# A four-layer convolution and LoRA kernel: where the ends of the downsampled rows are corrected, and how the last layer leaves the chip

**Trace summary.** The page is one execution under the profiler, slowest core; times in us unless marked ns, Lnnn a source line. Parts: engine busy times, 40 slices in busy tenths (PEclk is TensorE's granted clock), DMA queues, the critical chain, the costliest instruction groups (busy, mean ns, idle before and its releaser), DMA issues.

```text
span 1156.7 us, 47306 instructions
## 1 busy us (share of the span) xinstructions
PE 1101.9 (95%) x22032; PEld 796.1 (69%) x22032; DVE 539.2 (47%) x1157; ACT 332.1 (29%) x705; POOL 509.2 (44%) x380
## 2 busy tenths in 40 slices
PE   5899999999999999999999999999998999999997
PEld 4456777777766777777667777677676776776765
DVE  5774555344544444544444354544333354443343
ACT  2323333133332223223223223323221223222221
POOL 2536736345634544355353551465444243654300
PEclk9999999999999999999999999999999999999999
DMA  5455300010514000002124000003223000001011
GB/s 148 172 193 175 114 3 2 3 47 22 202 58 147 3 3 3 2 3 103 75 75 148 4 3 2 3 2 103 76 75 109 5 3 3 2 3 75 3 38 37
DMA packets 22307, 64.92 MB, mean 56 GB/s; under 512 B 4768, under 2 KB 5856, under 8 KB 17888
## 3 DMA queue, kind: packets, MB, share of 16 engines
q1 hardware_dynamic: 20576, 61.50, 14.8%
q10 hardware_dynamic: 1536, 0.40, 0.2%
HBM read 44.07 MB, written 17.83 MB: 54 GB/s over the span
## 4 chain that ended last, share of the span: by engine, by line
PE 76%; DVE 13%; issue 2%; DMA 2%; ACT 0%; DVEq 0%
PE bank_a L1554 14%; PE bank_b L1554 14%; PE bank_a L108 10%; PE bank_b L108 9%; PE bank_a L91 5%; DVE y L1248 4%; PE bank_b L91 2%; PE bank_b L67 2%; PE bank_a L67 2%; PE bank_b L79 2%; PE bank_a L79 2%; DVE y3t_lo L1303 2%; DMA out_x<-out_tile 2%; PE bank_b L1512 1%; PE bank_a L1512 1%
## 5 line engine op out<-in xcount | busy, mean ns | idle before, releaser
L1120 POOL TENSOR_TENSOR xs<-x,tab 128x512 f32<-128x512 f32 x96 | 112.4, 1179 | 418.1 <-DVE x L1317 418.1
L1107 POOL TENSOR_TENSOR sums<-raw 128x896 f32<-128x896 f32 x62 | 128.5, 2094 | 73.8 <-ACT raw L1158 73.8
L108 PE MATMUL bank_a<-y,wv 32*64 32x256 f32 x4096 | 119.9, 380 | 3.5 <-issue 3.5
L108 PE MATMUL bank_b<-y,wv 32*64 32x256 f32 x4096 | 115.5, 375 | 2.8 <-issue 2.8
L1554 PE MATMUL bank_b<-w_hi,y3t_hi 128*128 128x512 f32 x256 | 106.2, 415 | 6.7 <-DVE y3t_lo L1303 5.1
L1554 PE MATMUL bank_a<-w_hi,y3t_hi 128*128 128x512 f32 x256 | 106.5, 416 | 4.0 <-DVE y3t_lo L1303 3.4
L108 PEld LDWEIGHTS bank_a<-y,wv 32*64 32x64 f32 x4096 | 94.5, 132 | 21.9 <-issue 6.8
L108 PEld LDWEIGHTS bank_b<-y,wv 32*64 32x64 f32 x4096 | 94.0, 130 | 18.2 <-issue 4.1
L1554 PE MATMUL bank_a<-w_lo,y3t_hi 128*128 128x512 f32 x256 | 101.1, 395 | 0.0
L1554 PE MATMUL bank_b<-w_lo,y3t_hi 128*128 128x512 f32 x256 | 100.8, 394 | 0.0
L1136 POOL TENSOR_TENSOR x<-x,ob 128x512 f32<-128x512 f32 x64 | 80.0, 1285 | 0.0
(11 more groups left out here) (320 smaller groups left out, 1963.3 us busy)
## 6 DMA issues: line engine op xcount, KB each, us to landing
w_hi<-w_scratch SPq DMA_DIRECT2D x9, 1024.0 KB, 5.8
w_lo<-w_scratch SPq DMA_DIRECT2D x9, 1024.0 KB, 8.2
x_in<-in_x SPq DMA_DIRECT2D x32, 256.0 KB, 4.3
out_x<-out_tile SPq DMA_DIRECT2D x32, 256.0 KB, 2.3
w_raw<-in_w SPq DMA_DIRECT2D x3, 1024.0 KB, 8.7
w_scratch<-w_hi SPq DMA_DIRECT2D x3, 1024.0 KB, 4.1
w_scratch<-w_lo SPq DMA_DIRECT2D x3, 1024.0 KB, 7.9
w_raw<-w_scratch SPq DMA_DIRECT2D x2, 1024.0 KB, 9.5
```

The costliest lines, as they stand in the source:

```text
L108: last = pe.matmul(banks[b][2 * CH * h:2 * CH * (h + 1), HALF * u:HALF * (u + 1)], keep["wv"][rows, a, SPAN - q:SPAN - q + 2].rearrange("p ...
L1107: g_.tensor_tensor(sums[i][:], pairs[:, :, one[0], one[1]:one[1] + SPAN], pairs[:, :, other[0], other[1]:other[1] + SPAN], ALU.add).then_i ...
L1120: nc.gpsimd.tensor_tensor(xs[:, b, 1:LEN + 1], src[:, b], column(n, T_S, b).broadcast_to((P, LEN)), ALU.mult).then_inc(xs_ready, 1)
```

**Starting point.**

- measured, 3 runs: 1156.78 us median (1156.51 to 1156.8)
- the profiled execution: its time, its span: 1158.54 us, 1156.7 us
- granted TensorE clock, mean: 0.994 of full speed
- PE (TensorE matmul) busy: 1101.9 us, 95%
- PEld (weight loads, overlap PE) busy: 796.1 us, 69%
- DVE (VectorE) busy: 539.2 us, 47%
- POOL (GpSimd) busy: 509.2 us, 44%
- ACT (ScalarE) busy: 332.1 us, 29%
- chain that ended last: PE 76%, DVE 13%, issue 2%, DMA 2%
- PE idle ahead of L108 (`span_tiles`), released by "issue": 3.5 us (bank_a) and 2.8 us (bank_b)
- stores of the output, 32 of 256 KB, from issue to landing: 2.3 us median
- loads of `x_in`, 32 of 256 KB: 4.3 us
- reloads of kept weights, 9 of 1024 KB for each part: 5.8 us (hi), 8.2 us (lo)

**Reference program.**

```
for l in range(4):
    x = x + ffn_l(cond_l(x, cond_512))
# cond_l: four convolutions of 3 taps whose weights are scaled and normalised per sample from a style vector:
#   same -> upsample x2 and blur [1,3,3,1] -> same -> blur and downsample x2; 32 channels in and out
# ffn_l: y @ W_l (512x512) + bias + a low-rank part:
#   0: a fixed mixture of LoRAs; 1: top 2 of 8 experts, rank 16;
#   2: 16 LoRAs of rank 32 mixed by a gate, plus a shared one; 3: top 1 of 4 experts, rank 8
```

**Patch.** Five things are done together.

1. The correction of the two end positions is added into the PSUM banks of the span, in four VectorE adds of 128x4 ahead of the evacuation, where one add of 128x16 in `y3` came after all of it. Its table no longer carries the output scale, which the evacuation applies. `te` takes one operation where it took two.
2. In layers 0 and 2, edge_1 moves from behind `base(m, 0)` to just before the inner product and into a lin bank; edge_2 moves from behind `base(m, 1)` to just before the outer product.
3. VectorE makes the first low part of the transposed data between its two evacuations of conv0.
4. Layer 3's result is written into `x` and stored from there; GpSimd waits for these stores before it refills `x` in layer 0. Two `out_tile` buffers go.
5. Reloads of kept weights go as eight transfers of 256 KB, each issued when the one before has landed, in place of two of 1 MB; those for layer 0 are issued after the stores of the phase.

```diff
 def evacuate_3(n):   # ScalarE
-    act.wait_ge(cc_done, n + 1)
-    for b in ON_ACT:
+    for i, b in enumerate(ON_ACT):
+        act.wait_ge(ends_ready, tiles(n, i + 1))
...
 def edges_3(n):      # VectorE
-    v.tensor_tensor(te[:], edge_3_ps(n)[:, 0:GROUP]..., tab[:, T_O:T_O + 2]..., ALU.mult).then_inc(te_ready, 1)
+    v.tensor_tensor(te[:], edge_3_ps(n)[:, 0:GROUP]..., keep["tab"][..., T_E:T_E + 4, ...]..., ALU.add).then_inc(te_ready, 1)
     dve.wait_ge(te_ready, n + 1)
-    then(v.tensor_tensor(flat, flat, tab[:, T_E:T_E + 4], ALU.add))
 def evacuate_3(n):   # VectorE
     dve.wait_ge(cc_done, n + 1)
+    for b in (*ON_ACT, *ON_DVE):
+        ends = conv_banks(n)[b][:].rearrange("p (u i) -> p u i", u=2)[:, :, 0:HALF:HALF - 1]
+        v.tensor_tensor(ends, ends, te[:, b], ALU.add).then_inc(ends_ready, 1)
+    dve.wait_ge(ends_ready, tiles(n, ROWS))
     for b in ON_DVE:
         for u in range(2):
             v.tensor_scalar(y3[:, b, u], conv_banks(n)[b][:, HALF * u:HALF * (u + 1)], ...).then_inc(y3_dve, 1)
-    dve.wait_ge(y3_act, tiles(n, ROWS))
-    dve.wait_ge(y3_dve, tiles(n, ROWS))
-    ends = y3[:, :, :, 0:HALF:HALF - 1]
-    v.tensor_tensor(ends, ends, te[:].rearrange("p e u b -> p b u e"), ALU.add).then_inc(ends_ready, 1)
 def residual(m, b):
-    if l < LAYERS - 1: ... result = x[g][:, b]
-    else: result = out_tiles[b % 2][:]; dve.wait_ge(stored[b % 2], ...)
-    v.tensor_tensor(result, lin_ps(m, b)[:], x[g][:, b], ALU.add).then_inc(x_ready, 1)
+    v.tensor_tensor(x[g][:, b], lin_ps(m, b)[:], x[g][:, b], ALU.add).then_inc(x_ready, 1)
 # VectorE's order of a phase
-    evacuate_0(n); turned(m, (0, 1))
+    evacuate_0(n, ON_DVE[:1]); turned(m, (0,)); evacuate_0(n, ON_DVE[1:]); turned(m, (1,))
     edges_0(n); turned(m, (2, 3))
     if layer(m) in (0, 2):
-        residual(m, 0); edges_1(n); last_taps(n); residual(m, 1); edges_2(n); effective(m, 0); residual(m, 2); residual(m, 3)
+        residual(m, 0); last_taps(n); residual(m, 1); effective(m, 0); edges_1(n); residual(m, 2); edges_2(n); residual(m, 3)
         effective(m, 1)
 # TensorE
 def turn(m):
-    pe.wait_ge(ends_ready, m + 1)
 # TensorE's order in layers 0 and 2
-    base(m, 0); edge1(n); base(m, 1); edge2(n); effective(m, 0); inner_product(n + 1); base(m, 2); outer_product(n + 1)
+    base(m, 0); base(m, 1); effective(m, 0); edge1(n); inner_product(n + 1); base(m, 2); edge2(n); outer_product(n + 1)
     base(m, 3); effective(m, 1)
 # SyncE
 def load_weights(u, l):
+    landed = 16 * 2 * KB * (loads(u) - 1)
     for i in range(2):
-        sp.dma_start(w[u % 2][i][:].bitcast(F32), scratch["w"][i, l]).then_inc(w_loaded[u % 2], 16)
+        for k in range(KB):
+            if landed:
+                sp.wait_ge(w_loaded[u % 2], landed)
+            sp.dma_start(w[u % 2][i][:, k].bitcast(F32), scratch["w"][i, l, :, k]).then_inc(w_loaded[u % 2], 16)
+            landed += 16
 # GpSimd, before it refills x in layer 0
+    if n >= STEP:
+        pool.wait_ge(stored[g], 16 * ROWS * (n // STEP))
```

More of the change, by code:

```diff
@@ L400, in _ @@
                 a.activation(w0_add[:, p], w0_ps[p][:], ACT.Copy).then_inc(w0_copied, 1)
-            act.wait_ge(keep["cc_done"], 1)
             act.wait_ge(table_ready, 1)
-            for b in ON_ACT:
+            for i, b in enumerate(ON_ACT):
+                act.wait_ge(keep["ends_ready"], i + 1)
                 for u in range(2):
@@ L650, in bias_3 @@
                     scale = table[:, :, l, T_O:T_O + 2]
[L651 to L654, removed]
+                    for kind in (1, 2):
+                        v.tensor_copy(table[:, :, l, T_E + 2 * kind - 2:T_E + 2 * kind],
+                                      bias3_ps[l][:, kind].rearrange("p u (i c) -> p i u c", i=ITERS))
+                    then(v.tensor_tensor(table[:, :, l, T_BO:T_BO + 2], scale,
+                                         bias3_ps[l][:, 0].rearrange("p u (i c) -> p i u c", i=ITERS), ALU.mult))
                     out = table[:, :, l, T_BO:T_BO + 2]
@@ L675, in _ @@
             dve.wait_ge(keep["e3_done"], 1)
-            v.tensor_tensor(te[:], bank_b[1][:, 0:GROUP].rearrange("p (e u b) -> p e u b", e=2, u=2),
-                            table[:, 0, 0, T_O:T_O + 2, 0:ROWS].unsqueeze(1).broadcast_to((P, 2, 2, ROWS)),
-                            ALU.mult).then_inc(keep["te_ready"], 1)
+            v.tensor_tensor(te[:], bank_b[1][:, 0:GROUP].rearrange("p (e u b) -> p b u e", e=2, u=2),
+                            table[:, 0, 0, T_E:T_E + 4, 0:ROWS].rearrange("p (e u) b -> p b u e", e=2),
+                            ALU.add).then_inc(keep["te_ready"], 1)
             dve.wait_ge(keep["te_ready"], 1)
-            flat_te = te[:].rearrange("p e u b -> p (e u) b")
-            then(v.tensor_tensor(flat_te, flat_te, table[:, 0, 0, T_E:T_E + 4, 0:ROWS], ALU.add))
             dve.wait_ge(keep["sums_ready"], 2)
@@ L693, in _ @@
             dve.wait_ge(keep["cc_done"], 1)
+            for b in (*ON_ACT, *ON_DVE):
+                ends = bank_b[b][:].rearrange("p (u i) -> p u i", u=2)[:, :, 0:HALF:HALF - 1]
+                v.tensor_tensor(ends, ends, te[:, b], ALU.add).then_inc(keep["ends_ready"], 1)
+            dve.wait_ge(keep["ends_ready"], ROWS)
             for b in ON_DVE:
@@ L697, in _ @@
                                     column(T_BO + u, b), ALU.mult, ALU.add).then_inc(keep["y3_dve"], 1)
-            dve.wait_ge(keep["y3_act"], 4)
-            dve.wait_ge(keep["y3_dve"], 4)
-            ends = y3[:, :, :, 0:HALF:HALF - 1]
-            v.tensor_tensor(ends, ends, te[:].rearrange("p e u b -> p b u e"), ALU.add).then_inc(keep["ends_ready"], 1)
             def shared_added(chunks):
@@ L852, in _ @@
                 if p == 2:
-                    pe.wait_ge(keep["ends_ready"], 1)
+                    pe.wait_ge(keep["y3_act"], ROWS)
+                    pe.wait_ge(keep["y3_dve"], ROWS)
                 pe.matmul(w2_ps[p][:], as2[:, p * P:(p + 1) * P], bs2, start=True, stop=True).then_inc(w2_done, 1)
@@ L899, in main_program @@
     w = [[sb(f"w{u}_{part}", [P, KB, LEN], F32R) for part in ("hi", "lo")] for u in range(2)]
-    out_tiles = [sb(f"out_tile{u}", [P, LEN]) for u in range(2)]
     ident = keep["ident"]
@@ L959, in logit_ps, with edge_1_ps @@
         return lin_banks(m)[2]
+    def edge_1_ps(n):
+        return conv_banks(n)[0] if layer(n - 1) in (1, 3) else lin_banks(n - 1)[0]
     def edge_2_ps(n):
-        return lin_banks(n - 1)[3 if layer(n - 1) in (1, 3) else 0]
+        return lin_banks(n - 1)[3 if layer(n - 1) in (1, 3) else 1]
     def edge_3_ps(n):
@@ L1071, in _ @@
                     load_adapters(it + 1)
[L1073 to L1076, removed]
                 if n % STEP == 1 and 0 < it < ITERS:
@@ L1086, in _ @@
                         sp.wait_ge(x_ready, tiles(m, b + 1))
-                        sp.dma_start(io["out"][group(m)][:, b], out_tiles[b % 2][:]).then_inc(stored[b % 2], 16)
+                        sp.dma_start(io["out"][group(m)][:, b], x[m % 2][:, b]).then_inc(stored[m % 2], 16)
+                if n % STEP == STEP - 1 and it + 1 < ITERS:
+                    sp.wait_ge(lin_done, tiles(n - 1, 0))
+                    sp.wait_ge(w_kept, 32 * 3)
+                    load_weights(USES * (it + 1), 0)
             for u in range(2):
-                sp.wait_ge(stored[u], 16 * GROUPS * 2)
+                sp.wait_ge(stored[u], 16 * ROWS * ITERS)
         @block.gpsimd
@@ L1243, in then, with evacuate_0 @@
                 dve.wait_ge(rchain, steps)
-            def evacuate_0(n):
+            def evacuate_0(n, slots):
                 dve.wait_ge(c0_done, n + 1)
-                for r in ON_DVE:
+                for r in slots:
                     v.tensor_scalar(y0[:, r, :, PAD:PAD + HALF], conv_banks(n)[r][:].rearrange("p (i t) -> p t i", t=2),
@@ L1262, in edges_1 @@
                 dve.wait_ge(e1_done, n + 1)
-                v.tensor_tensor(b_e[:], edge_view(conv_banks(n)[0]), edge_factor(n, 0), ALU.mult).then_inc(b_e_ready, 1)
+                v.tensor_tensor(b_e[:], edge_view(edge_1_ps(n)), edge_factor(n, 0), ALU.mult).then_inc(b_e_ready, 1)
             def edges_2(n):
@@ L1270, in edges_3 @@
                 at = ROWS * (n % 2)
-                tab = keep["tab"][:, n // STEP, layer(n), :, at:at + ROWS]
                 dve.wait_ge(e3_done, n + 1)
-                v.tensor_tensor(te[:], edge_3_ps(n)[:, 0:GROUP].rearrange("p (e u b) -> p e u b", e=2, u=2),
-                                tab[:, T_O:T_O + 2].unsqueeze(1).broadcast_to((P, 2, 2, ROWS)),
-                                ALU.mult).then_inc(te_ready, 1)
+                v.tensor_tensor(te[:], edge_3_ps(n)[:, 0:GROUP].rearrange("p (e u b) -> p b u e", e=2, u=2),
+                                keep["tab"][:, n // STEP, layer(n), T_E:T_E + 4, at:at + ROWS]
+                                .rearrange("p (e u) b -> p b u e", e=2), ALU.add).then_inc(te_ready, 1)
                 dve.wait_ge(te_ready, n + 1)
```

(37 more changed lines are left out.)

**Outcome.** Faster: a run takes 2.3% less time than it did.

The changed kernel takes 1130.85 us (median of 4, 1127.95 to 1132.77) against 1156.79 us (1156.51 to 1158.63): a ratio of 0.9765, 95% interval 0.9748 to 0.9783. The gain is 26 us where 17 were forecast, and the time lies just under the range of 1131 to 1150. The profiled execution took 1127.95 us, the fastest of the four, and that of the kernel before 1158.54 us, 2 us above its median: the two traces lie 30.6 us apart, so their rows flatter the change by almost 5 us.

What follows compares the result with a forecast made beforehand. TensorE, busy 1101.9 of 1156.7 us, was taken as the bound. Removed waits of about 15.5 us, 1.5 for product order and 1 for issue gaps, less 1 for new waits, gave -17 us: 1140 us, range 1131 to 1150.

Steps and rivals of the forecast that it cites:

- the stalls of TensorE's instruction stream: Issue gaps ahead of the span, 6.3 us in five places, perhaps from large transfers beside instruction fetch; shorter transfers may return 1 us.
- The low part: First products wait 8.5 us in 26 phases for it; made one evacuation earlier, it should save 7 us.
- The ends: Transposes wait 5.3 us in 8 phases for the add in y3; PSUM adds, covered by conv0, should remove all.
- The stores from `x`: Storing from x should free edge_3 of its 3.3 us wait behind out_tile.
- The order of products: An edge product leaves the middle of `base` in 16 phases, an estimated 0.1 us each, 1.5 us saved.
- New waits: Some of the savings turn up as a new wait on TensorE; 1 us taken off the gain.
- The way to the other side: PSUM adds stalled beside GpSimd or late serial reloads: 0.7 us more in 31 phases, 1162 us; chance of slower 0.04.
- a set of eight reloads: Serial weight transfers, off the path: 20 to 25 us in a phase of about 33, landing before that group's conv0.

**Why the forecast had the direction and missed the size.**

The kernel was forecast 17 us faster, at 1140 us (1131 to 1150), and measured 26 us faster, at 1130.85. TensorE was busy 95% of the time and the gain came out of its gaps, as argued. The step that failed was the size of one term: the stalls of TensorE's instruction stream, held up by the reloads of kept weights, were to give back 1 us and gave back 7 to 9.

**The main cause, up to 19 of the 26 us: shorter waits of TensorE and longer runs of its products.** With the reloads of kept weights left out of both kernels (their later rounds multiply by whatever lies in the buffers), the old one took 1147.91 us and the new one 1129.06: 18.9 us lie outside the reloads (in the two profiled executions 3.5 us of this lie ahead of the first span, perhaps by chance, so 15 to 19). These terms had been forecast at 16. The sections of TensorE with the reloads in place make them about 15 us, divided as follows, with no run for each part by itself:

- *The low part.* Making the first low part between the two evacuations of conv0 was to save 7 us. The section from the first transpose to the first product fell by 5.1 us over 31 phases (2.34 to 2.12 us in a plain phase), and the recorded waits from 8.5 to 2.4 us. Right in kind, 2 us too high: the first transposes and the high part, which the low part needs, now set the start.
- *The ends.* Adding the correction in PSUM was to save all 5.3 us of the wait for it. The recorded waits fell by 2.7 us, the conv0 sections of the phases concerned by about 4, an estimate; 2.6 us remain in the last phase, where the wait is for the evacuation, with no conv0 to cover it. That the last phase differs stood in the old row (longest wait 2.5 of 5.3 us in 8 waits).
- *The stores from `x`* were to save 3.3 us; the section ahead of edge_3 in layer 3 fell by 3.8 us.
- *The order of products* was put at 1.5 us. In layers 0 and 2 two blocks of 12 products with an edge product between them took 2.96 and 2.99 us from start to start, and 24 in a row take 5.65 to 5.75. That is 0.2 to 0.3 us in each of 15 phases, 3.8 us, not 0.1 us each. The edge product still takes its own 0.36 us elsewhere; the break cost this on top.
- *New waits* were put at 1 us, to be taken off; 1.4 us came, in four phases where edge_1 waits for `y_e`.

The chain of the kernel before, one phase of layer 0 (start, duration):

```profile
658.30 3.35 PE bank_b L91 x91
...
661.68 1.53 DVE y L1248 x2
663.21 0.61 DVE y3t_lo L1303
...
663.91 3.01 PE bank_a L1554 x12
666.92 0.20 PE bank_b L121 x8
...
667.29 3.00 PE bank_a L1554 x12
```

The chain of the changed kernel in the same phase:

```profile
644.91 3.33 PE bank_b L91 x91
648.25 0.60 PE bank_a L1454 x4
...
648.87 0.61 ACT y3t_hi L1180
649.50 0.70 DVE y3t_lo L1309
...
650.30 5.81 PE bank_a L1557 x24
```

From the start of conv0 to the first product the old phase takes 663.91 - 658.30 = 5.61 us and the new one 650.30 - 644.91 = 5.39 us. VectorE's two evacuations (1.53 us) have left the chain, but its new members are almost as long.

**The rest, 7 to 9 us, and the failed step: the reloads.** They cost 10.7 us before (1158.65 with them, 1147.91 without) and 1.8 us after (1130.85 and 1129.06, from two sets of runs): 8.9 us less. With the 18.9 us this makes 28 and not 26, as the kernel before took 1156.79 us in one set of runs and 1158.65 in the other. The forecast took the 6.3 us of idle time ahead of the span as all there was of such stalls, and gave back 1 us of it. By the sections there were about 18 us in spans and conv0, an estimate, since part of a stall is booked as busy time of overlapping matmuls; 3.4 and 1.4 us remain. What is late are instructions: in nine traces of these kernels TensorE stood idle 22 times for 0.45 us or more ahead of a span or conv0 instruction with nothing to wait for, and each time it went on 1.2 to 1.6 us after a 16 KB packet of instructions had landed. In the longest of these gaps, 2.84 us, this packet started 5.1 us after the span, and 2.1 us after it when the reloads were left out. That the new reloads, in form and place, do this by themselves is shown in the old kernel: with them alone it took 1147.25 against 1157.43 us. With the reloads of layer 0 at the new place, behind the stores, it takes both small pieces and pacing: there, in the changed kernel, eight pieces of 256 KB issued at once took 1142.62 us, two paced transfers of 1 MB 1141.63, and the paced small ones 1130.85.

**What stays open.** With the reloads of layer 0, three of the nine, ahead of the stores as before the change, the form made no difference in the changed kernel: with two transfers of 1 MB issued together it took 1134.13 us and with the paced small ones 1134.91 (ratios 0.9791 and 0.9808 to the kernel before, each measured beside it). So in the finished kernel the new reloads are worth some 3 us against the old ones, with overlapping intervals, not 10, and the rest of the change removed part of the stalls without any pacing. Why the place decides whether the form counts is not known; no run moved the program against its packets of instructions.

**The way to the other side** was that the short adds in PSUM stall beside GpSimd, or that serial reloads land too late (1162 us). Neither happened: the 124 adds took 159 to 171 ns each, and TensorE never waited for reloaded weights, though a set of eight reloads took 25 to 27 us where 20 to 25 were expected.

**What to carry to other kernels.**

On an engine that is nearly always busy, compare the length of whole sections between phases of the same kind; what one section takes above its undisturbed length is the stall, and the idle rows show only a part of it. Background transfers that nobody waits for can still hold up an engine with a long instruction stream: look whether its idle time ends just after a packet of the instruction queue has landed. Try small transfers, each issued after the last has landed, and measure each at more than one place: here the cure was worth 11 to 12 us at one place and nothing at the other. A wait hidden behind other work in every phase may be bare in the last one: look at its longest instance ahead of adding it up.

**What the runs showed of the hardware beyond what was expected.**

- With 1 MB transfers one at a time the longest span section took 11.15 us and with two at once 11.44, against 7.10 undisturbed; with the same 2 MB in paced pieces of 256 KB it took 8.30 us, hardly more than with no reload at all (8.13 and 8.17).
- A VectorE add of 16 elements per partition with both operands in SBUF took up to 1782 ns while GpSimd worked. Of the 31 adds, the 20 that ran beside one of GpSimd's adds each ended 0.04 to 0.05 us after it, and the 11 others took 189 to 193 ns. The kernel before, timeline:

```profile
795.89 4.14 POOL L1107 TENSOR_TENSOR sums<-raw 128x896 f32<-128x896 f32 x2
...
798.30 1.78 DVE L1298 TENSOR_TENSOR y<-y,te 128x16 f32<-128x16 f32 x1
```

The new adds read one operand from PSUM and write there. Of the 124, 40 start under a running `sums`, and none is held. Changed kernel, source view (min/median/max ns):

```profile
L1298 DVE TENSOR_TENSOR bank_a<-bank_a,te x64: 159/160/171, 123.5 to 1101.9; 128x4 f32<-128x4 f32 x64
```

The Trainium skill, "GPSIMD Engine Reference", section "1. Specifications", lists contention between GpSimd and VectorE instructions with two SBUF inputs. Both rows agree with it.
